# Self-attention stage of a perceiver block: single-precision scores and value products, head statistics in two pieces, a layer norm measured once, and a new order of work

### What is the reference?

```python
h = layernorm(x)                          # outer norm of the block
ln = layernorm(h) * ln_w + ln_b           # norm of the attention layer
# fp8lin: divide by in_scale, clip to 448, round to bf16, then fp8; then a product with an fp8 weight
q  = ln16(fp8lin(ln, wq,  q_in_scale))    # 16 heads, each with a layer norm of its 128 features
qx = ln16(fp8lin(ln, wqx, qx_in_scale))   # 16 heads, for the later cross attention
k  = ln8(fp8lin(ln, wk, k_in_scale))      # 8 heads
v  = fp8lin(ln, wv, v_in_scale)           # 8 heads
core = softmax(q @ k.T / sqrt(128)) @ v   # within each sequence of 64 tokens
# later stages: cross attention with qx, output product, a second attention, a feed-forward part
```

### What does the change do?

Scores and value products are single float32 matmuls, so queries, keys, values and probabilities need no pairs; ACT writes turned heads straight to their places, and POOL splits the cross-attention queries alone. The second layer norm is computed from the first one's variance instead of measured. The low parts of the key and value weights move from DVE to POOL, and ACT writes their scaled float32 copies for that (4 more ACT instructions). The order of the preparation and of the lists changes. The statistics of a tile's first 16 heads are taken inside `attend`, between the probabilities and the value products. The last tile is rounded and stored in two halves.

```diff
-        tf = sb("tf", [P, 2, 512])
-        qT = sb("qT", [P, 2, BT, NH * S], F16)
+        qT = sb("qT", [P, BT, NH * S])
+        qxf = sb("qxf", [P, 4, 512])
...
-        PE_ORDER = [("s", 0), ("s", 1), ("v", 0), ("v", 1), ("t", 0), ("t", 1), ("t", 2), ("t", 3), ("e", 0), ("e", 1),
-                    ("p", 0), ("p", 1), ("p", 2), ("p", 3), ("t", 4), ("t", 5), ("e", 2), ("e", 3),
-                    ("o", 0), ("o", 1), ("o", 2), ("o", 3), ("t", 6), ("t", 7), ("t", 8), ("t", 9)
-                    ] + [("e", i) for i in range(4, 10)]
+        PE_ORDER = [("s", 0), ("s", 1), ("v", 0), ("v", 1), ("t", 0), ("t", 1), ("e", 0), ("e", 1), ("t", 2), ("t", 3),
+                    ("p", 0), ("p", 1), ("p", 2), ("p", 3), ("e", 2), ("e", 3), ("t", 4), ("t", 5),
+                    ("o", 0), ("o", 1), ("o", 2), ("o", 3), ("t", 6), ("t", 7), ("e", 4), ("e", 5), ("e", 6), ("e", 7),
+                    ("t", 8), ("t", 9), ("e", 8), ("e", 9)]
...
-            def split_heads(T):
+            def split_queries(T):
+                for i in range(4):
+                    u = 4 + i
+                    gp.wait_ge(turned, T * HU + u + 1)
...
+            def low_weights(n):
+                for k in range(KC):
+                    gp.wait_ge(wide_ready, KC * (n - 4) + k + 1)
+                    gp.tensor_tensor(wp[:, 1, k, n * 1024:(n + 1) * 1024], wst[n % 4][:, k],
+                                     wp[:, 0, k, n * 1024:(n + 1) * 1024], ALU.subtract).then_inc(wvk_ready, 1)
...
                 elif kind == "s":
-                    pe.wait_ge(parts_ready, (t + 1) * HU)
+                    pe.wait_ge(turned, (t + 1) * HU)
                     for i in range(8):
                         g, b = 4 * j + i // 2, i % 2
-                        last = products(pe, tr[:, bank, i * S:(i + 1) * S],
-                                        [qT[:, n, b, g * P:(g + 1) * P] for n in range(2)],
-                                        [kT[:, n, b, g, :] for n in range(2)], True, True)
+                        last = pe.matmul(tr[:, bank, i * S:(i + 1) * S], qT[:, b, g * P:(g + 1) * P], kT[:, b, g, :],
+                                         start=True, stop=True)
...
-                        last = products(pe, tr[:, bank, i * P:(i + 1) * P],
-                                        [vv[:, n, g * D:(g + 1) * D] for n in range(2)],
-                                        [pt[:, n, 4 * j + i, :] for n in range(2)], True, True)
+                        last = pe.matmul(tr[:, bank, i * P:(i + 1) * P], vv[:, g * D:(g + 1) * D], pt[:, 4 * j + i, :],
+                                         start=True, stop=True)
...
-            for turn in range(2):
-                for i in range(TILES):
-                    ins = v.bn_stats(st[:, i, :], xs[:, i, :])
...
+            for i in range(TILES):
+                ins = v.bn_stats(st[:, i, :], xs[:, i, :])
+            c.done(ins)
+            spread(TILES, C, c)
+            c.done(v.tensor_tensor(t1[:, 0:n], rs[:, 0:n], rs[:, 0:n], ALU.mult))
+            c.done(v.scalar_tensor_tensor(var[:, 0:n], var[:, 0:n], -EPS, t1[:, 0:n], ALU.add, ALU.mult))
+            c.done(v.tensor_scalar(var[:, 0:n], var[:, 0:n], EPS, None, ALU.add))
+            rsqrt(v, c, t1[:, 0:n], var[:, 0:n], t2[:, 0:n])
...
-            for m in range(4):
-                for k in range(KC):
-                    v.wait_ge(y_scaled, KC * m + k + 1)
-                    quantise(c, k * T, T).then_inc(mg_ready, 1)
-                low_weights(min(m, 2) * 2 + max(m - 2, 0), min(m + 1, 2) * 2 + max(m - 1, 0))
+            low_weights(0, 2)
+            rounding(0)
+            rounding(1)
+            low_weights(2, 4)
+            rounding(2)
...
             def attend(t, c):
...
-                split_v(t)
-                for j in range(4):
-                    v.wait_ge(pthi_ready, t * 4 + j + 1)
-                    v.tensor_tensor(pt[:, 1, 4 * j:4 * j + 4, :].rearrange("p u n -> p (u n)"), tr[:, bank_of(("p", j))],
...
+                if t + 2 < TILES:
+                    moments(t + 2, range(4))
...
+                    if t == TILES - 1 and j % 2:
+                        v.wait_ge(y_ready, t * 4 + j + 1)
+                        quantise(c, 1024 * (j // 2), 1024).then_inc(core_rounded, 1)
...
-            normalise(0, c)
-            normalise(1, c)
+            normalise(0, c, range(HU))
+            rounding(3)
+            normalise(1, c, range(HU))
...
-                    normalise(t + 2, c)
+                    normalise(t + 2, c, range(4, HU))
```

More of the change, by code:

```diff
@@ L50, in done, with mark @@
         self.eng.wait_ge(self.sem, self.turn * self.total + self.base + self.n)
+    def mark(self, ins):
+        ins.then_inc(self.sem, 1)
+        self.n += 1
     def end(self):
@@ L104, in project_queries_and_self_attend @@
         raw = sb("raw", [P, NHEADS, D])
-        tf = sb("tf", [P, 2, 512])
-        qT = sb("qT", [P, 2, BT, NH * S], F16)
+        qT = sb("qT", [P, BT, NH * S])
+        qxf = sb("qxf", [P, 4, 512])
         qxT = sb("qxT", [P, 2, BT, NH * S], F16)
[L109 to L112, removed]
+        wst = [wst_own[:, 0], wst_own[:, 1], qT[:], qxf[:].rearrange("p u n -> p (u n)").rearrange("p (k n) -> p k n", k=KC)]
+        kT = sb("kT", [P, BT, G, S])
+        vv = sb("vv", [P, G * D])
         pp = sb("pp", [P, 2 * G, P])
         sm = sb("sm", [P, 2 * G, S])
-        pt = sb("pt", [P, 2, 2 * G, P], F16)
+        pt = sb("pt", [P, 2 * G, P])
         catc = sb("catc", [P, NH, P], F16)
@@ L202, in wait_bank @@
             if n < 0:
[L203 removed]
+                eng.wait_ge(turned, HU if isinstance(t, int) and t == 0 else t * HU + UNITS[n][1] + 1)
                 return
             kind, i = UNITS[n]
[L206 removed]
+            sem_, value = {"s": (sub_ready, t * 2), "t": (turned, (t + 1) * HU), "p": (pt_ready, t * 4),
                            "o": (y_ready, t * 4)}[kind]
@@ L294, in store_core @@
             def store_core(t):
+                if t == TILES - 1:
+                    for half in range(2):
+                        sp.wait_ge(core_ready, t + half + 1)
+                        sp.dma_start(scr_core[t, :, half * 1024:(half + 1) * 1024],
+                                     catc[:, 8 * half:8 * half + 8, :].rearrange("p h n -> p (h n)")).then_inc(core_stored, 16)
+                    return
                 sp.wait_ge(core_ready, t + 1)
@@ L313, in _, with rounded_input @@
             gp.memset(pp[:], 0.0).then_inc(ident_ready, 1)
-            def split_heads(T):
[L317 to L322, removed]
+            def split_queries(T):
+                for i in range(4):
+                    u = 4 + i
+                    gp.wait_ge(turned, T * HU + u + 1)
+                    if i == 0 and T >= 1:
                         gp.wait_ge(q_stored, T * 16)
-                    gp.sem_inc(passed, 1)
-                    src = tf[:, u % 2].rearrange("p (h b s) -> p h b s", h=4, b=BT)
-                    hi, lo = unit_dst(u, 0), unit_dst(u, 1)
+                    src = qxf[:, i].rearrange("p (h b s) -> p h b s", h=4, b=BT)
+                    hi, lo = (qxT[:, part, :, 4 * i * S:(4 * i + 4) * S].rearrange("p b (h s) -> p h b s", s=S)
+                              for part in range(2))
                     gp.tensor_scalar(hi, src, 1.0, 0.0, ALU.mult, ALU.add).then_inc(pool, 1)
-                    gp.wait_ge(pool, T * HU + u + 1)
-                    gp.tensor_tensor(lo, src, hi, ALU.subtract).then_inc(parts_ready, 1)
-            for m in range(4):
+                    gp.wait_ge(pool, T * 4 + i + 1)
+                    gp.tensor_tensor(lo, src, hi, ALU.subtract).then_inc(qx_parts, 1)
+            def rounded_input(m):
                 for k in range(KC):
@@ L336, in _, with keep_core @@
                                      ).then_inc(xq_ready, 1)
-            def keep_core(t):
-                gp.wait_ge(core_rounded, t + 1)
-                if not (isinstance(t, int) and t == 0):
+            def low_weights(n):
[3 more added lines that the diff above has]
+                                     wp[:, 0, k, n * 1024:(n + 1) * 1024], ALU.subtract).then_inc(wvk_ready, 1)
+            def keep_core(t, half=None):
+                gp.wait_ge(core_rounded, t + 1 + (half or 0))
+                if t > 0:
                     gp.wait_ge(core_stored, t * 16)
-                gp.sem_inc(passed, 1)
+                gs = slice(0, G) if half is None else slice(half * G // 2, (half + 1) * G // 2)
                 for b in range(BT):
-                    m, y = (w[:].rearrange("p (g b h s) -> p b g h s", g=G, b=BT, h=HPG)[:, b] for w in (mg, yf))
-                    ins = gp.tensor_tensor(catc[:].rearrange("p (g h) (b s) -> p b g h s", g=G, b=BT)[:, b], m, y,
+                    m, y = (w[:].rearrange("p (g b h s) -> p b g h s", g=G, b=BT, h=HPG)[:, b, gs] for w in (mg, yf))
+                    ins = gp.tensor_tensor(catc[:].rearrange("p (g h) (b s) -> p b g h s", g=G, b=BT)[:, b, gs], m, y,
```

(112 more changed lines are left out.)

78 lines of the change are left out of this document (39 added, 39 removed).

### Where does the old version spend its time?

One profiled execution on the slowest core, in us unless ns is written; L12 is line 12 of the kernel. 1 busy time (PEld: TensorE's weight loads), 2 busy tenths in 40 slices (PEclk: granted clock), 3 DMA queues, 4 the chain that ended last, 5 costly groups with the idle time before them and its releaser, 6 DMA issues. The chain is left out here.

```text
span 2798.2 us, 50477 instructions
## 1 busy us (share of the span) xinstructions
PE 2278.0 (81%) x18514; PEld 1812.5 (65%) x18514; DVE 2104.4 (75%) x4502; ACT 1554.5 (56%) x3129; POOL 1571.4 (56%) x1619
## 2 busy tenths in 40 slices
PE   2466662699999999999999999999999999855556
PEld 1243441578877877877877877877877878644334
DVE  8888885477787778778787787778778787558763
ACT  4455451566666666666666666666666667411211
POOL 2465655766766766767666766766767655340000
PEclk8687875999999999999999999999999999977778
DMA  2001103110010010110110111010010100073100
GB/s 105 16 29 40 46 23 115 55 38 31 26 50 32 25 44 34 31 44 32 32 38 31 34 43 32 32 44 26 31 52 25 32 9 1 1 271 96 40 12 8
DMA packets 74482, 119.45 MB, mean 43 GB/s; under 512 B 21168, under 2 KB 56576, under 8 KB 73216
## 3 DMA queue, kind: packets, MB, share of 16 engines
q1 hardware_dynamic: 74240, 116.23, 12.3%
HBM read 94.20 MB, written 22.02 MB: 42 GB/s over the span
## 5 line engine op out<-in xcount | busy, mean ns | idle before, releaser
L71 PE MATMUL x_kc<-x_wk,x_ctxT 128*128 128x256 f16 x4992 | 622.8, 274 | 52.8 <-POOL x_ctxT L975 40.0
L997 POOL TENSOR_TENSOR x_kT<-x_kf,x_kT 128x512 f16<-128x512 f32 (+1 forms) x448 | 629.6, 1405 | 37.3
L71 PE MATMUL x_ox<-x_ctxp,x_pt 128*128 128x256 f16 x4992 | 619.0, 273 | 0.0
L995 POOL TENSOR_SCALAR x_kT<-x_kf 128x512 f16<-128x512 f32 (+1 forms) x448 | 288.2, 643 | 583.8 <-ACT x_kf L1067 581.8
L71 PEld LDWEIGHTS x_kc<-x_wk,x_ctxT 128*128 128x128 f16 x4992 | 481.6, 98 | 131.6 <-issue 40.2
L71 PEld LDWEIGHTS x_ox<-x_ctxp,x_pt 128*128 128x128 f16 x4992 | 486.3, 98 | 70.1 <-DVE x_on L1328 14.0
L1055 ACT ACTIVATE x_kraw<-x_kc 128x512 f32<-128x512 f32 (+1 forms) x448 | 254.3, 568 | 426.3 <-PE x_kc L71 214.5
L1263 DVE TENSOR_REDUCE x_ss<-x_sq 128x4 f32<-128x512 f32 (+1 forms) x448 | 283.1, 642 | 230.5 <-ACT x_sq L1059 228.9
L1320 DVE TENSOR_TENSOR x_pt<-x_tp,x_pt 128x512 f16<-128x512 f32 (+1 forms) x512 | 297.4, 584 | 117.5 <-ACT x_pt L1094 113.7
L1067 ACT ACTIVATE x_kf<-x_tp,x_hv 128x512 f32<-128x512 f32 (+1 forms) x448 | 330.7, 755 | 76.5 <-PE x_tp L1146 72.7
L1181 PE MATMUL x_tp<-x_ident,x_pb 128*128 128x128 f32 x1664 | 256.5, 274 | 52.8 <-ACT x_pb L1088 50.6
(11 more groups left out here) (234 smaller groups left out, 3181.5 us busy)
## 6 DMA issues: line engine op xcount, KB each, us to landing
x_stage<-in_ctxT SPq DMA_DIRECT2D x32, 800.5 KB, 4.3
x_stage<-in_ctx SPq DMA_DIRECT2D x16, 896.0 KB, 5.1
x_stage<-in_ctx SPq DMA_DIRECT2D x16, 640.0 KB
scr_q<-a_qxT SPq DMA_DIRECT2D x8, 1024.0 KB, 3.9
x_qs<-scr_q SPq DMA_DIRECT2D x16, 512.0 KB, 5.4
scr_core<-a_catc SPq DMA_DIRECT2D x8, 512.0 KB, 2.6
scr_x<-x_catx SPq DMA_DIRECT2D x8, 512.0 KB, 2.6
f_area<-in_wprojT SPq DMA_DIRECT2D x4, 1024.0 KB, 11.4
```

The costliest lines, as they stand in the source:

```text
L71: last = pe.matmul(out, lhs[i], rhs[j], start=start and n == 0, stop=stop and n == len(parts) - 1)
L995: gp.tensor_scalar(dst[0], src, 1.0, 0.0, ALU.mult, ALU.add).then_inc(khi_ready, 1)
L997: gp.tensor_tensor(dst[1], src, dst[0], ALU.subtract).then_inc(kT_ready, 1)
```

### What were the times without the change?

| what | value |
|---|---|
| time, median of 3 runs | 2799.34 us (2798.98 to 2803.84) |
| the profiled execution, its own time | 2799.96 us |
| its span | 2798.2 us |
| busy in the span | PE 81%, DVE 75%, ACT 56%, POOL 56% |
| first instruction of the second stage | 459.86 us |
| DVE idle until the first scaled input (start 30.12 us) | 4.96 us |
| DVE starts tile 0's scores (L636) | 132.77 us |
| DVE idle before each of the ten groups of tile 1's statistics, 104.96 to 120.71 us, awaiting ACT | 0.37 to 1.42 us |
| busy from 200 to 250 us | PE 30.3, DVE 44.8, ACT 25.9, POOL 31.5 us; granted clock 0.80 |
| float32 matmul 128x128, mean (L503, first stage) | 336 ns |
| float32 matmul 128x256, mean (L1918, third stage) | 419 ns |
| float16 matmuls of the value products of one tile (from 237.32 us) | 48 in 2.84 us |
| POOL's last two subtractions (L346, from 452.14 us) | 4.64 us |
| L588 beside POOL's work, and in the last tile | 2.06 us and 1.23 us |

### What did the forecast say?

DVE was taken to bound the first stage; 38 us from six inner tiles, 25 from preparation and 14 from the tail sum to 77 us, or 2722 us; about 6 us off for float32 products gave 2728 us, range 2707 to 2754.

### What happened to the run time?

New time over old: 0.9724, so faster.

The changed kernel takes 2723.39 us (median of 4 runs, 2720.36 to 2726.19) against 2800.69 us of the kernel before in the same comparison: a ratio of 0.9724, interval 0.9712 to 0.9736, so 77.3 us less. The profiled execution took 2720.36 us, its span is 2718.6 us.

| stretch | before, us | after, us | less, us | forecast |
|---|---|---|---|---|
| preparation, to tile 0's scores | 132.77 | 104.68 | 28.1 | 25 |
| six inner tiles, to tile 6's scores | 267.69 | 225.42 | 42.3 | 38 |
| last two tiles, to the second stage | 59.40 | 49.34 | 10.1 | 14 |
| second and third stage | 2338.34 | 2339.16 | -0.8 | 0 |

A forecast was written before the change was run, and what follows sets the result against it.

The forecast's parts named there:

- DVE's own lost work: Inner tiles: DVE loses low parts of values (1.40 us) and probabilities (2.48 us), and about 0.4 us of small statistics operations.
- POOL's relief: Inner tiles: POOL splits 4 of 10 units, so DVE operations slowed beside it may gain 0.8 us.
- The sum: Inner tiles: lost DVE work, shorter waits and POOL's lighter load make 6 to 6.5 us a tile, 38 us over six.
- bound the stage: First stage: DVE bounds it, an inner tile lasting 44.36 us with waits of only 2.25 us and 1.95 us.
- The statistics of 16 heads: Inner tiles: about 3.1 us of statistics, moved and not removed, fill most of the one wait left.
- One wait of 2.5 us: Inner tiles: two waits, 4.2 us together, become one ahead of the core output, with an estimated 2.5 us left.
- The float32 value products: Inner tiles: float32 products may take 5.4 us against 2.84 us and end the remaining wait; about 6 us off the gain.
- The layer norm measured once: Preparation: the second measurement, some 6.2 us, goes, against some 3 us for the added square root chain.
- The weights given to POOL: Preparation: 9.1 us of weights, two pairs of 4.56 us, go from DVE to POOL.
- The preparation: Before tile 0's scores: one measurement less, weights moved to POOL and idle time filled, together about 25 us.
- The tail: Last two tiles: the 6.28 us key-part wait and splits go, halving overlaps rounding with POOL's 4.64 us; about 14 us.
- The forecast's rival: Cross attention: denser first-stage work lowers PE's clock by 4%, some 75 us come back, about 2803 us; chance of slower 0.03.

### Why was the prediction right in its time, and wrong in several of its terms?

The forecast was 2728 us in a range of 2707 to 2754 us; 2723.4 us was measured. The main cause of the gain is that POOL no longer makes float16 pairs of queries and keys. With those pairs alone put back into the changed kernel, the time was 2782.6 us: 59 of the 77 us were gone. With the same amount of POOL work on data that nobody reads it was 2766.4 us, so 43 us are the price of POOL's work itself, by way of the operations of DVE beside it, and not of waiting for its results. The other 16 us came only with the real pairs. In that run a wait of 6.28 us for POOL's key parts stands again ahead of the last tile, and DVE waits 3.97 us ahead of the third projected bank's statistics instead of 2.65 to 2.99; no run parts these waits from the two staging buffers and the scores' three matmuls.

The step that failed: the forecast sized the inner tile by DVE's own lost work (3.9 us of low parts of values and probabilities a tile) and gave POOL's relief 0.8 us a tile. Measured, it is the other way round. With the low parts of values and probabilities put back the kernel took 2721.5 us, no more than without: they fit into idle time that the changed kernel has anyway, and the float32 value products are slower than the float16 ones (3.74 against 2.84 us a tile). POOL's work on queries and keys was worth 5.7 us a tile (259.66 against 225.42 us for six tiles). The two errors had opposite signs, which is why 38 us forecast for the six tiles met 42.3 us measured. That this number came out close is luck. The sum had a slip too: its terms (1.40, 2.48 and 0.4 us of work, 1.7 us of waits, 0.8 us beside POOL) make 6.8 us a tile and 41 us for six, where 6 to 6.5 us and 38 us were written.

Point by point:

- DVE was forecast to bound the stage. It was busy for 202 of 225 us in the inner tiles after the change. But a busy share held hidden waiting: an operation of 0.2 us is shown as 2.38 us busy when POOL is at work on a subtraction.
- The statistics of 16 heads, moved ahead of the value products, were forecast to fill a wait with about 3.1 us: right. In one piece again they cost 3.15 us a tile, 2738.2 us in all.
- One wait of 2.5 us was forecast to be left ahead of the core output. One of 2.46 us was left, but for the third evacuated bank of projections and not for the value products, so the size was met by chance.
- The float32 value products were forecast at 5.4 us a tile against 2.84 us, from a mean of 0.336 us for each. They took 3.74 us; a cost of 0.9 us a tile and not of 2.6.
- The layer norm measured once was forecast at 3.2 us. With the norm measured twice again the kernel was 5.4 us slower (2728.8 us) and the first scores came 5.8 us later. The added square root chain cost the 3 us that were forecast; but the forecast began to count at the second measurement and so left out the scaling of all rows ahead of it, 2.67 us, which goes too.
- The weights given to POOL were forecast at 9.1 us. Back on DVE they delayed the first scores by only 2.7 us, since with the weights on POOL the rounding and the small operations of DVE meet more of its work (2.62 against 0.68 us for one operation, 5.4 us in all). That kernel took 2732.1 us, but the rest of its 8.7 us lies in stretches that the edit does not touch, and stays unexplained. The preparation still gained 28.1 us against 25 forecast; on the kernel before, single-precision scores alone shortened it by 5.1 us, which the forecast did not have.
- The tail was forecast at 14 us and gave 10.1. The wait of 6.28 us for key parts went, and the last tile but one took 20.3 us against 29.8. The last tile took 29.0 us against 29.6: the traces show no gain from rounding and storing it in two halves, as the stretch from the first core output to the end of POOL's last subtraction took 13.8 us against 13.2; no run puts the whole back. And where the low parts had stood (3.87 us and a wait of 0.34 us), DVE now waits 4.03 us for the first value product.
- The later stages gave nothing back (2338.3 and 2339.2 us, granted clock 0.96 in the second and third stage of both). The forecast's rival, that a lower clock there takes it all, is refuted.

The parts do not add up. Single-precision scores alone, on the kernel before, gained 37.4 us; everything else without them 16.6 us (2799.2 to 2782.6 us); both together 77 us. The traces show where most of the missing 23 us lie. As long as POOL makes the pairs of the keys, its subtraction of the core output starts 3.6 us later and runs on beside DVE's small operations on the statistics. In the kernel before, DVE's statistics of 40 heads (7.82 us, not slowed) covered most of that subtraction, and only one small operation met it, with 1.59 us where it takes 0.23 us without the pairs:

```profile
247.87 7.82 DVE L613 BATCH_NORM_STATS2 a_st<-a_raw 128x6 f32<-128x128 f32 x40
252.57 4.67 POOL L346 TENSOR_TENSOR a_catc<-a_mg,a_yf 128x1024 f16<-128x1024 f32 x2
255.73 1.59 DVE L560 TENSOR_TENSOR a_mean<-a_st 128x40 f32<-128x40 f32 x1
```

With only 24 heads measured there (4.73 us) and the key pairs still made, the subtraction falls onto two small operations, which then take 4.75 us, and the stretch up to the scaling of the heads is 3.5 us longer than in the changed kernel. So the pairs cost 3.5 us a tile at this place after the other changes and 1.4 us before them: 2.1 us more, some 13 us for six tiles. The waits of DVE that come with the pairs are 2.2 us a tile against 1.0, another 7 us, and in the preparation the pairs cost 8.5 us against 5.1.

The page "SBUF — State Buffer" of the Trainium skill, section "Who interferes with whom", says that a DVE instruction with two SBUF inputs contends with a POOL instruction that reads SBUF, and that one with a single SBUF input outside the two-port modes does not. The traces agree: the small operations with two inputs go from 0.2 to 2.38 us beside POOL, the statistics of 24 heads with one input take 4.72 and 4.73 us without and with the added load. The operation of the rounding that took 2.62 instead of 0.68 us has a single input; no run shows in which mode it ran.

The page "FP8 and Floating Point Precision" of the Trainium skill, section "TensorE Precision Notes", counts four passes for a true float32 product. The trace shows two matmul records for each and 3.74 us for 16 of them, 0.23 us each, against 0.18 us for three float16 matmuls: float32 costs somewhat more time than the pairs, as four passes against three would.

### What carries over to other kernels?

Ask of an engine that bounds a stage how much of its busy time is its own: compare the same operation with and without work on GpSimd beside it. Work taken off GpSimd paid more here than work taken off the bounding VectorE itself, because VectorE's removed operations had stood where it would have waited anyway. And place a long GpSimd subtraction beside VectorE operations that it does not slow; a shift of 3.6 us decided about 3.5 us a tile once the statistics beside it were short.

### What did the runs show that had not been expected?

- VectorE operations on 128x40 elements took 2.38 us beside a GpSimd subtraction of 128x1024 elements, and 0.20 to 0.22 us without; the statistics operations on 128x128 elements did not change. GpSimd is slowed as well: its split subtraction took 3.07 us beside VectorE's rounding and 1.16 us elsewhere in the same tile.
- 3.88 us of VectorE work per tile could be put back, together with value products that are 0.9 us shorter on TensorE, for nothing (2721.5 against 2723.4 us).
- TensorE's granted clock in the inner tiles was lower where VectorE was delayed: 0.86 in the changed kernel, 0.78 with GpSimd's old load. In one tile of each the same 8 projection matmuls took 1.89 us at 1.00 and 3.62 us at 0.50.
